# A decoder for up to 128 keys: mask in the keys and V, exponentials from the score banks, two row strips at once, a new order of a group's work

## The chip, the cores and the metric

The kernel runs on one core of one Trainium2 chip. The metric is the device time of one execution in microseconds (us), all data in fp32. Engines: PE (matrix products; PEld is its loading of the stationary operand), DVE (vector), ACT (scalar, activations), POOL (GpSimd), SP (issues DMA). Each has its own queue and works it in order; they wait for one another through semaphores.

## The reference, cut to what matters

B = 32 batches of S = 112 tokens of D = 256 channels, a context of 375 tokens per batch. Two layers. Layer 0 (attention with 1024 fixed keys, cross attention to the context with a bias, a soft mixture of 64 experts) isn't touched here. Layer 1 is the decoder:

```
# recurrent part (R)
xa = ln(x); xp = shift(xa)                     # the token before
k, v, r = (xa*rate + xp*(1-rate)) @ W.T        # for three rates and matrices
wkv = scan over the 112 tokens (log-sum-exp recurrence of k, v with decay w)
x1 = x + sigmoid(r) * wkv
xb = ln(x1); kc = square(relu(mix(xb) @ Wck.T))        # 1024 wide
x = ln(x1 + sigmoid(mix(xb) @ Wcr.T) * (kc @ Wcv.T))
# attention to the context (T), 16 heads of 16 channels
q, k, v = x @ Wq, ctx @ Wk, ctx @ Wv
scores = q k / 4;  scores[key number > lens[b]] = -1e6
x = ln(x + concat_heads(softmax(scores) @ v) @ Wo)
# linear layer with 4-bit block quantisation (T)
x = ln(x + quant(x) @ quant(weight).T + bias)
```

`lens` is 69 for every batch here, so at most 69 of the 375 keys count.

## The kernel before, in words

The program runs the layers one after the other: `attention_blocks`, `expert_block`, `change_block` (normalises layer 0, turns and quantises layer 1's weights, and writes a flag `short` that is 1 if all lengths lie in 1 to 128), then `decoder_block` twice, each under an `If` on the flag: label "short" for 128 keys and "full" for 375. Here the short one runs; its tiles carry `short_` in the profile.

The decoder works on groups of G = 4 batches, NG = 8 groups. One list of names, `order`, sets the order of a group's work; each engine goes through the same list (`run_in_order`) and does what its `program` has for each name. R names are the recurrent part, T names attention and linear layer. In turn g the R names are of group g and the T names of group g - 1: the first turn has R alone, seven turns (a loop) both, the last turn T alone. In the list `decoder_order` has made, the 16 score blocks s0 to s15 of a group (a "quad", four heads of one batch) stand at even slots, and everything else is put at a slot of its own.

Products go to PSUM banks (2 KB per partition) in rings: `to_act` (three banks that ACT empties), `to_dve` (three that DVE empties), `scores` (two, DVE). PE's `fill` waits until a bank has been emptied, the other engine's `drain` until it is full. Where a turn lacks names, `make_up` lets the rings skip their fills.

For one quad in T: POOL spreads q over the heads (`expand`, L1942: for each batch 8 heads x 112 columns, all others zero), so that PE can take the scores of one head with all 128 rows (`s`, L1579, two fp32 instructions per head). DVE adds the mask, scales, writes the result to SBUF and takes the minimum of the negated scores, one head at a time (L1854). ACT takes the exponentials in SBUF (`e`, L1707). PE turns them (`pt`, L1495), ACT copies that (L1623), PE multiplies with V and its column of ones (`av`, L1596), DVE divides by that column's sum (L1863, L1865). After four quads a batch goes on alone: catT, wo, statD, rstdD, normD, scale, xs, clip, quant, xqT, lin, statE, rstdE, normE, store. In R `rec0` to `rec17` are the recurrence on DVE (112 x 8 = 896 columns each), `kc` and `vc` the products with Wck and Wcv (L1503, L1513).

The list of names is read by all engines in the same way:

```
for name in order.names:
    group = group_ahead if name[0] == order.ahead else group_behind
    if group is not None:
        make_up()
        program(*head_of(name[2:]), group)
```

## Time and profile before

| what | us |
|---|---|
| median of 3 runs (3367.89 to 3380.3) | 3371.5 |
| the profiled execution | 3364.99 |
| its span, first to last instruction | 3361.3 |
| busy: PE / PEld | 2685.0 / 2207.4 |
| busy: DVE / ACT / POOL | 1877.5 / 1247.5 / 496.0 |

The page has the span in 40 slices of 84 us; the decoder is the last 17:

```profile
PE   6889888689999999999999526676767676767685
DVE  1223333356566666666566642757575858575745
PEclk9999998889999999999999867787878787879786
```

Each digit is the busy share of a slice in tenths, and PEclk the granted TensorE clock in tenths of full speed. Matrix instructions are pipelined: one's duration is longer than the distance to the next. An fp32 product stands twice in the trace, so a turn's 64 heads are 128 instructions. "Idle before" is the time the engine stood before a group of instructions, with what ended it.

### The profile page before, as it was taken

The page shows a single profiled execution, that of the slowest core. Times are in us where ns is not written, and L with a number is a line of the kernel's source. Part 1 is how long each engine was busy: PE and PEld are TensorE (multiplying, and loading weights), DVE is VectorE, ACT ScalarE, POOL GpSimd, SP SyncE. Part 2 cuts the span into 40 slices and gives each one's busy share as a digit, 9 for nine tenths or more (in the row PEclk, how much of TensorE's full clock was granted, in tenths as well). Part 3 has the DMA queues.
Part 4 walks back from the last instruction along what each step waited for, and adds up shares of the span by engine and source line. Part 5 has one row for each costly group of instructions (what it writes and reads, how often), then busy time and mean ns, then how long its engine had stood idle before and what let it go on. Part 6 is the DMA issues. An engine that isn't in the chain of part 4 may idle for free. (4 is left out here: it accounts for less than half of the span.)

```text
span 3361.3 us, 50377 instructions
## 1 busy us (share of the span) xinstructions
PE 2685.0 (80%) x14958; PEld 2207.4 (66%) x14958; DVE 1877.5 (56%) x4897; ACT 1247.5 (37%) x2861; POOL 496.0 (15%) x339
## 2 busy tenths in 40 slices
PE   6889888689999999999999526676767676767685
PEld 4666665478888888888888413555555565655564
DVE  1223333356566666666566642757575858575745
ACT  2223322254444444444444122434343434343432
POOL 0100001111111111111111002121212121212120
PEclk9999998889999999999999867787878787879786
DMA  5222321013322223332322330000000000000000
GB/s 134 60 59 59 81 63 49 26 45 81 89 70 70 70 80 81 81 80 78 92 70 72 90 65 9 5 14 5 13 5 13 5 13 5 13 5 13 5 8 7
DMA packets 170890, 158.23 MB, mean 47 GB/s; under 512 B 32866, under 2 KB 164460, under 8 KB 170764
## 3 DMA queue, kind: packets, MB, share of 16 engines
q1 hardware_dynamic: 166668, 153.29, 17.2%
q10 hardware_dynamic: 4096, 3.67, 0.4%
q14 instruction: 97, 0.79, 0.1%
q8 instruction: 29, 0.48, 0.1%
HBM read 82.44 MB, written 7.34 MB: 27 GB/s over the span
## 5 line engine op out<-in xcount | busy, mean ns | idle before, releaser
L899 PE MATMUL experts_bank<-experts_w,experts_slotsT 128*128 128x256 f32 x2048 | 479.1, 379 | 0.5 <-DMA experts_bias<-in_L_ffn_b 0.5
L899 PEld LDWEIGHTS experts_bank<-experts_w,experts_slotsT 128*128 128x128 f32 x2048 | 382.4, 190 | 52.2 <-DMA experts_bias<-in_L_ffn_b 0.9
L1043 DVE SCALAR_TENSOR_TENSOR mixed<-mixed,experts_rescale,experts_bank 112x257 f32<-112x257 f32 x512 | 234.4, 475 | 228.0 <-PE experts_bank L909 227.8
L909 PE MATMUL experts_bank<-experts_y,experts_combineT 128*112 128x257 f32 x1024 | 285.3, 384 | 4.7 <-DMA experts_y<-experts_y_mixed 3.9
L868 PE MATMUL experts_bank<-experts_phi,x2T 128*112 128x128 f32 x2048 | 250.9, 277 | 44.5 <-DMA experts_phi<-in_L_ffn_phi 30.4
L1707 ACT ACTIVATE short_probs<-short_probs,short_least 112x128 f32<-112x128 f32 x512 | 163.0, 389 | 304.2 <-DVE short_least L1854 304.2
L868 PEld LDWEIGHTS experts_bank<-experts_phi,x2T 128*112 128x112 f32 x2048 | 241.1, 181 | 52.6 <-issue 33.3
L1058 POOL TENSOR_TENSOR experts_dispatch<-experts_dispatch,experts_factors 112x1024 f32<-112x1024 f32 x48 | 112.0, 2361 | 1027.6 <-DVE experts_factors L1017 1027.6
L879 PE MATMUL experts_bank<-experts_dispatch,X 112*128 112x128 f32 x2048 | 260.1, 278 | 3.9 <-POOL experts_dispatch L1058 3.9
L879 PEld LDWEIGHTS experts_bank<-experts_dispatch,X 112*128 112x128 f32 x2048 | 255.0, 194 | 11.5 <-POOL experts_dispatch L1058 4.2
L1034 DVE TENSOR_TENSOR experts_y_mixed<-experts_bank,experts_bias 128x512 f32<-128x512 f32 x256 | 176.2, 688 | 112.8 <-PE experts_bank L899 99.5
L1596 PE MATMUL short_bank<-short_v_rows,short_probsT 128*112 128x17 f32 x1024 | 146.7, 279 | 94.0 <-ACT short_probsT L1623 92.2
L923 ACT ACTIVATE experts_slotsT<-experts_bank 128x512 f32<-128x512 f32 x256 | 152.9, 597 | 173.2 <-PE experts_bank L879 173.2
L1503 PE MATMUL short_bank<-short_work,x2T 128*128 128x448 f32 x448 | 197.1, 576 | 25.2 <-DVE short_work L1814 10.4
L1596 PEld LDWEIGHTS short_bank<-short_v_rows,short_probsT 128*112 128x112 f32 x1024 | 147.1, 225 | 104.3 <-ACT short_probsT L1623 95.9
L909 PEld LDWEIGHTS experts_bank<-experts_y,experts_combineT 128*112 128x112 f32 x1024 | 167.7, 179 | 33.2 <-DVE mixed L1043 5.9
L1854 DVE CUSTOM_DVE_ANT_0 short_probs<-short_bank,short_mask 112x128 f32<-112x128 f32 x512 | 118.4, 287 | 116.8 <-PE short_bank L1579 106.4
L1579 PE MATMUL short_bank<-short_kT,short_q_heads 128*112 128x128 f32 x1024 | 165.2, 315 | 11.8 <-ACTq L106 5.7
L1579 PEld LDWEIGHTS short_bank<-short_kT,short_q_heads 128*112 128x112 f32 x1024 | 152.7, 213 | 24.8 <-issue 19.7
L923 ACT ACTIVATE experts_combine<-experts_bank 112x512 f32<-112x512 f32 x128 | 76.4, 597 | 241.6 <-PE experts_bank L868 241.6
L651 DVE CUSTOM_DVE_ANT_0 attn_probs<-attn_scores,attn_key_scale 112x1024 f32<-112x1024 f32 x32 | 39.2, 1225 | 223.7 <-PE attn_scores L475 223.7
L947 ACT ACTIVATE experts_combine<-experts_combine,experts_minus_top 112x128 f32<-112x128 f32 x512 | 151.3, 386 | 0.5
(305 smaller groups left out, 4723.6 us busy)
## 6 DMA issues: line engine op xcount, KB each, us to landing
experts_y<-experts_y_mixed SPq DMA_DIRECT2D x1024, 64.0 KB, 2.0
...
attn_x_in<-in_x SPq DMA_DIRECT2D x8, 448.0 KB, 10.6
```

The costliest lines, as they stand in the source:

```text
L868: last = nc.tensor.matmul(bank[0:S, i * SLOTS:(i + 1) * SLOTS], x2T[:, k, b * S:(b + 1) * S], phi[:, k, :], start=(k == 0), stop=(k == DC ...
L879: last = nc.tensor.matmul(bank[:, i * SLOTS:(i + 1) * SLOTS], X2[:, b, k * P:(k + 1) * P], dispatch[:, b, :], start=True, stop=True)
L899: last = nc.tensor.matmul(bank[:, i * D:(i + 1) * D], slotsT[:, k, (2 * pair + i) % HELD, n, :], w[:, n, k, :], start=(k == 0), stop=(k == ...
L909: nc.tensor.matmul(outs.banks[j % 2][0:S, 0:D + 1], combineT[:, j, :], y[:, Y_HOME[j // 8], j % 8, :], start=True, stop=True).then_inc(out ...
L923: nc.scalar.activation(destination, source_of(bank), ACT.Copy).then_inc(ring.moved, 1)
L947: nc.scalar.activation(combine[:, b, :], combine[:, b, :], ACT.Exp, bias=minus_top[:, b:b + 1]).then_inc(combine_ready, 1)
L1034: tt(y_mixed[:, n, :, :], bank[:, :].rearrange("p (q e) -> p q e", q=2), bias[:, n, :].unsqueeze(1).to_broadcast([P, 2, D]), ALU.add).then ...
L1043: nc.vector.scalar_tensor_tensor(sums, sums, rescale[:, j:j + 1], outs.banks[j % 2][0:S, 0:D + 1], ALU.mult, ALU.add).then_inc(outs.moved, 1)
L1503: last = nc.tensor.matmul(bank[:, 0:source(c).free_size()], matrix[:, c, e * P:(e + 1) * P], source(c), start=(c == 0), stop=(c == DC - 1))
L1579: last = nc.tensor.matmul(bank[0:S, i * KEYS:(i + 1) * KEYS], q_heads[:, b % 2, head // HP, head % HP + i, :], kT[:, b % 2, head // HP, :] ...
L1596: last = nc.tensor.matmul(bank[0:S, n * (HD + 1):(n + 1) * (HD + 1)], probsT[:, t, n, :], v_rows[:, b % 2, t, first + n, :], start=(t == 0 ...
L1707: nc.scalar.activation(probs[:, h // 4 % 2, h % 4, :], probs[:, h // 4 % 2, h % 4, :], ACT.Exp, scale=-1.0, bias=least[:, h:h + 1]).then_i ...
```

## The change

It touches the short decoder, two small instructions ahead of it, and one wait of SP. What it does:

- q: `expand`, `qT` and `q_heads` go. ACT writes q twice from the bank, scaled by -1/4 for the heads of even and of odd number and by 0 for the others (`of_parity`, made in `change_block`), so that a strip of 32 rows holds one head's channels and 16 zeros.
- Scores: one name `s` now fills two banks, eight heads of a batch. Its products take 32 rows each, by turns from two strips of the array.
- Mask: DVE subtracts the first key's column from all keys and multiplies by the valid flags (`k`), which changes no softmax; V's rows and its column of ones are multiplied by a flag per key on ACT (`v`). The tile `mask` goes.
- DVE takes only the minimum, one reduction over a whole bank (four heads). ACT takes the exponentials straight from the score bank (`e`), which it then frees. Four score banks; two for each other ring.
- `av` covers the 16 heads of a batch in one bank, with one reciprocal and one product on DVE. `ctx` and `k` take one bank each instead of two.
- The order of names is a list written out, `SHORT_ORDER`.

The diff, cut to its core:

```diff
+            dve.wait_ge(pooled, 3)
+            norm_step.done(dve, nc.vector.tensor_reduce(weights.of_parity, weights.of_head.rearrange("p (h a) -> p a h", a=2), AX.X, ALU.add))
+            norm_step.done(dve, nc.vector.tensor_scalar(weights.of_parity, weights.of_parity, -float(HD) ** -0.5, None, ALU.mult))
...
+SHORT_ORDER = (
+    "R.statA0 R.statA1 R.normA T.keep R.rstdA T.ctx2 T.k1 T.s0 R.xaT0 R.xaT1 T.s1 R.mix0 T.e0 R.mix1 T.k2 R.change0 "
+    "T.e1 T.pt0 T.e2 T.s2 R.scan_max0 T.pt1 R.mix2 R.kvr0 R.kvr1 T.e3 R.scan_max1 R.kvr2 R.rec0 R.kvr3 T.e4 R.rec1 "
+    "R.kvr4 R.rec2 R.kvr5 T.pt2 T.pt3 R.soft_r T.s3 T.pt4 T.av0 R.exp_decay T.load2 R.scan_sum0 T.e5 R.scan_sum1 "
+    "R.log_sum T.e6 T.s4 T.e7 R.rec3 R.rec4 T.catT0 T.pt5 T.load3 T.e8 R.rec5 T.wo0 T.v2 T.rstdD0 T.v1 R.rec6 R.rec7 "
+    "T.statD0 R.exp_quad T.pt6 R.rec8 R.rec9 T.normD0 R.rec10 T.scale0 T.xs0 T.s5 R.rec11 R.scan_aa0 R.scan_aa1 "
+    "T.clip0 R.rec12 T.pt7 R.load1 T.pt8 T.e9 R.rec13 R.rec14 R.rec15 T.e10 T.ctx3 T.av1 T.e11 R.log_den T.pt9 R.ctx0 "
+    "R.rec16 T.quant0 R.rec17 T.pt10 R.exp_cost T.k3 T.catT1 R.wr0 T.xqT0 R.rstdB R.wr1 R.statB0 T.pt11 R.statB1 T.v3 "
+    "T.lin0 R.normB T.statE0 T.wo1 R.change1 T.s6 R.remix0 R.k0 R.remix1 R.xbT0 R.xbT1 T.statD1 T.e12 T.normD1 T.e13 "
+    "T.scale1 T.av2 T.pt12 R.kc0 T.rstdD1 R.kc1 R.gate0 T.xs1 R.kc2 T.rstdE0 T.normE0 R.kc3 R.kc4 T.clip1 R.gate1 "
+    "T.store0 R.kc5 T.quant1 T.s7 T.xqT1 T.catT2 T.lin1 T.e14 T.e15 T.wo2 T.statD2 T.pt13 T.statE1 T.normD2 T.rstdD2 "
+    "T.scale2 T.xs2 R.kc6 T.clip2 T.pt14 T.pt15 T.normE1 T.quant2 T.rstdE1 R.kc7 T.av3 T.xqT2 T.catT3 T.lin2 T.wo3 "
+    "T.statD3 T.normD3 T.scale3 T.statE2 R.soft_gate R.vc0 R.statC0 T.rstdD3 T.xs3 T.normE2 R.exp_gate T.clip3 "
+    "T.store1 T.rstdE2 T.quant3 R.vc1 R.statC1 R.v0 R.rstdC R.normC T.xqT3 T.lin3 R.x4T0 T.statE3 R.x4T1 T.rstdE3 "
+    "T.store2 R.ctx1 T.store3 R.q0 R.q1 T.normE3 R.load0"
+).split()
...
+        q_of = sb("q_of", [P, 2, DC, TOK])
+        ctxT = sb("ctxT", [P, 2, DC, KEYS])
+        key_number, valid_key, ones = sb("key_number", [P, 1]), sb("valid_key", [P, 2]), sb("ones", [P, HEADS])
...
+        probs, probsT = sb("probs", [S, 4, 4, KEYS]), sb("probsT", [ROWS, 2, QUADS, 4, S])
...
+        counts = (2, 2, 4)
+    else:
+        order = Order(decoder_order(NQ, QUADS, CHUNKS, HF), "R", fills | {"ctx": DC, "s": 1})
+        counts = (3, 3, 2)
...
+                        after_first(sp, norm_c.moments_ready, g, g * G)
...
+                    elif name == "s" and SHORT_KEYS:
+                        b = j // 2
+                        if j == 0:
+                            pe.wait_ge(to_act.moved, done(to_act, "q1", g))
+                        if j % 2 == 0:
+                            pe.wait_ge(to_dve.moved, done(to_dve, f"k{b}", g))
+                        two = [scores.fill() for n in range(2)]
+                        pe.wait_ge(scores.moved, two[1][1])
+                        for i in range(4):
+                            for n, (bank, empty) in enumerate(two):
+                                last = nc.tensor.matmul(bank[0:S, i * KEYS:(i + 1) * KEYS], q_of[strip(j, n), i % 2, i // 2, b * S:(b + 1) * S],
+                                                        kT[strip(j, n), b % 2, i // 2, :], start=True, stop=True)
+                                if i == 3:
+                                    last.then_inc(scores.full, 1)
+                    elif name == "pt" and SHORT_KEYS:
+                        pe.wait_ge(scores.moved, exps_of(j, g))
+                        turn(to_act, [probs[:, j % 4, i, :] for i in range(4)], S)
+                    elif name == "av" and SHORT_KEYS:
+                        later = max(f"v{j}", f"pt{4 * j + 3}", key=lambda part: done(to_act, part, 0))
+                        pe.wait_ge(to_act.moved, done(to_act, later, g))
+                        bank, empty = to_dve.fill()
+                        pe.wait_ge(to_dve.moved, empty)
+                        for quad in range(QUADS):
+                            for i in range(4):
+                                head = head_at(quad, i)
+                                last = nc.tensor.matmul(bank[0:S, head * (HD + 1):(head + 1) * (HD + 1)], probsT[:, j % 2, quad, i, :],
+                                                        v_rows[:, j % 2, 0, head, :], start=True, stop=True)
+                        last.then_inc(to_dve.full, 1)
...
+                    elif name == "q" and SHORT_KEYS:
+                        bank, filled = to_act.drain()
+                        act.wait_ge(to_act.full, filled)
+                        nc.scalar.activation(q_of[:, 0, j, :], all_tokens(bank), ACT.Copy, scale=weights.of_parity[:, 0:1])
+                        nc.scalar.activation(q_of[:, 1, j, :], all_tokens(bank), ACT.Copy, scale=weights.of_parity[:, 1:2]).then_inc(to_act.moved, 1)
...
+                    elif name == "v" and SHORT_KEYS:
+                        act.wait_ge(valid_ready, g * G + (j + 1))
+                        two_before(act, to_dve, lambda b: f"av{b}", j, g)
+                        only = valid_key[:, j % 2:j % 2 + 1]
+                        bank, filled = to_act.drain()
+                        act.wait_ge(to_act.full, filled)
+                        nc.scalar.activation(v_rows[:, j % 2, 0, :, HD], ones[:, :], ACT.Copy, scale=only)
+                        nc.scalar.activation(v_rows[:, j % 2, 0, :, 0:HD], bank[:, 0:D].rearrange("p (h e) -> p h e", e=HD), ACT.Copy,
+                                             scale=only).then_inc(to_act.moved, 1)
+                    elif name == "pt" and SHORT_KEYS:
+                        move(probsT[:, j // 4 % 2, j % 4, :, :].rearrange("p n s -> p (n s)"), lambda bank: bank[:, 0:4 * S])
+                    elif name == "e" and SHORT_KEYS:
+                        bank, filled = scores.drain()
+                        act.wait_ge(least_ready, g * NQ + (j + 1))
+                        act.wait_ge(scores.full, filled)
+                        for i in range(4):
+                            last = nc.scalar.activation(probs[:, j % 4, i, :], bank[0:S, i * KEYS:(i + 1) * KEYS], ACT.Exp, scale=-1.0,
+                                                        bias=least[:, 4 * j + i:4 * j + i + 1])
+                        last.then_inc(scores.moved, 1)
...
+                        step.raised(tt(valid[:, j % 2, :], position[:, :], weights.lens[:, batch].to_broadcast([P, KEYS]), ALU.is_le))
+                        dve.wait_ge(to_act.moved, done(to_act, *((f"v{j - 2}", g) if j >= 2 else (f"v{j + 2}", g - 1))))
+                        tt(valid_key[:, j % 2:j % 2 + 1], key_number[:, :], weights.lens[:, batch], ALU.is_le).then_inc(valid_ready, 1)
+                        step.settle(dve)
+                        bank, filled = to_dve.drain()
+                        two_before(dve, scores, lambda b: f"s{2 * (b) + 1}", j, g)
+                        dve.wait_ge(to_dve.full, filled)
+                        for e in range(DC):
+                            last = stt(kT[:, j % 2, e, :], bank[:, e * KEYS:(e + 1) * KEYS], bank[:, e * KEYS:e * KEYS + 1], valid[:, j % 2, :],
+                                       ALU.subtract, ALU.mult)
+                        last.then_inc(to_dve.moved, 1)
+                    elif name == "s" and SHORT_KEYS:
+                        for n in (2 * j, 2 * j + 1):
+                            dve.wait_ge(scores.full, g * NQ + (NQ + n + 1))
+                            hold(dve)
+                            nc.vector.tensor_reduce(least[:, 4 * n:4 * n + 4], scores.banks[n % 4][0:S, :].rearrange("s (h k) -> s h k", h=4),
+                                                    AX.X, ALU.min).then_inc(least_ready, 1)
+                    elif name == "av" and SHORT_KEYS:
+                        bank, filled = to_dve.drain()
+                        dve.wait_ge(to_dve.full, filled)
+                        heads = bank[0:S, 0:HEADS * (HD + 1)].rearrange("s (h e) -> s h e", h=HEADS)
+                        inverse = inv_sums[:, j * HEADS:(j + 1) * HEADS]
+                        step_t.done(dve, nc.vector.reciprocal(inverse, heads[:, :, HD]))
+                        tt(cat[:, j % 2, :].rearrange("s (h e) -> s h e", h=HEADS), heads[:, :, 0:HD],
+                           inverse.unsqueeze(2).to_broadcast([S, HEADS, HD]), ALU.mult).then_inc(to_dve.moved, 1)
...
+                        if SHORT_KEYS and (j >= 1 or not (isinstance(g, int) and g == 0)):
+                            dve.wait_ge(to_dve.moved, done(to_dve, f"lin{(j - 1) % G}", g if j >= 1 else g - 1))
...
```

## Rows read from the trace of the kernel before

**Rows 1.** Windows: us; PE, PEld, DVE, ACT, POOL busy (x count); PEclk; DMA share; GB/s.

```profile
1962.00:2102.25 140.25, 65.29 (x208) 40.33 (x209) 49.95 (x89) 31.43 (x51) 22.95 (x17) 0.70 0.09 14
...
2166.88:2330.65 163.77, 116.77 (x600) 92.22 (x599) 108.74 (x336) 65.06 (x162) 35.53 (x26) 0.79 0.03 10
...
3235.00:3361.30 126.30, 79.13 (x429) 67.28 (x427) 63.76 (x272) 38.27 (x120) 17.91 (x14) 0.66 0.02 7
```

**Rows 2.** In order of time, the first turn: start, us, engine, line, what [idle before].

```profile
1994.74 1.09 DVE L1761 TENSOR_TENSOR short_work<-short_decayed,short_decay 128x896 f32<-128x896 f32 x1 [7.34 <-ACT short_soft_r L1630]
...
2027.96 1.09 DVE L1801 TENSOR_TENSOR short_work<-short_work,short_quad 128x896 f32<-128x896 f32 x1 [1.02 <-ACT short_quad L1678]
...
2040.12 2.48 DVE L1814 SCALAR_TENSOR_TENSOR short_work<-short_change,x2T,short_padded 128x448 f32<-128x448 f32 x4 [4.36 <-POOL short_change L1919]
...
2083.98 0.69 DVE L1738 TENSOR_TENSOR short_x<-short_bank,short_gate 112x512 f32<-112x512 f32 x1 [5.46 <-PE short_bank L1513]
...
2088.26 1.38 DVE L1102 TENSOR_SCALAR short_x<-short_x,short_momentsC,short_rstdC 112x256 f32<-112x256 f32 x4 [0.34 <-ACT short_rstdC L1096]
...
2099.05 2.04 PE L1579 MATMUL short_bank<-short_kT,short_q_heads 128*112 128x128 f32 x8 [2.65 <-POOL short_q_heads L1942]
```

**Rows 3.** In order of time, PE, a turn of the loop and the end.

```profile
2331.16 1.54 PE L1596 MATMUL short_bank<-short_v_rows,short_probsT 128*112 128x17 f32 x8
...
2338.23 1.04 PE L1579 MATMUL short_bank<-short_kT,short_q_heads 128*112 128x128 f32 x8
...
2387.65 4.69 PE L1503 MATMUL short_bank<-short_work,x2T 128*128 128x448 f32 x12
...
2392.18 0.36 PE L1495 MATMUL short_bank<-ident,short_xs 112*128 112x112 f32 x2
...
2392.37 0.87 PE L1596 MATMUL short_bank<-short_v_rows,short_probsT 128*112 128x17 f32 x8
...
2393.09 0.42 PE L1495 MATMUL short_bank<-ident,short_ctx_rows 128*128 128x128 f32 x2
...
2394.90 13.98 PE L1513 MATMUL short_bank<-x2T,short_quad 128*112 128x256 f32 x64
...
2492.97 0.63 PE L1495 MATMUL short_bank<-ident,short_xs 112*128 112x112 f32 x2 [11.45 <-DVE short_xs L1889]
...
3337.40 0.58 PE L1495 MATMUL short_bank<-ident,short_cat 112*128 112x112 f32 x2
```

**Rows 4.** By line, one turn (2166.88 to 2330.65): busy us, mean ns | idle before.

```profile
L1854 DVE CUSTOM_DVE_ANT_0 short_probs<-short_bank,short_mask 112x128 f32<-112x128 f32 x64 | 14.8, 287 | 12.0 <-PE short_bank L1579 10.6 <-DVE short_work L1794 0.3 <-DVE short_p L1274 0.3
...
L1863 DVE RECIPROCAL short_inv_sums<-short_bank 112x4 f32<-112x4 f32 x16 | 2.9, 180 | 7.8 <-PE short_bank L1596 7.8
...
L1865 DVE TENSOR_TENSOR short_cat<-short_bank,short_inv_sums 112x64 f32<-112x64 f32 x16 | 3.6, 224 | 0.6
...
L1263 DVE TENSOR_REDUCE short_amax<-short_p 112x8 f32<-112x256 f32 x4 | 1.7, 420 | 0.1
...
L1738 DVE TENSOR_TENSOR short_x<-short_bank,short_gate 112x512 f32<-112x512 f32 x2 | 1.4, 692 | 11.4 <-PE short_bank L1513 11.4
...
L1707 ACT ACTIVATE short_probs<-short_probs,short_least 112x128 f32<-112x128 f32 x64 | 20.4, 389 | 37.8 <-DVE short_least L1854 37.8
...
L1623 ACT ACTIVATE short_ctxT<-short_bank 128x128 f32<-128x128 f32 x8 | 1.8, 267 | 0.3 <-PE short_bank L1495 0.3
...
L1942 POOL TENSOR_TENSOR short_q_heads<-short_qT,x2T 128x896 f32<-128x896 f32 x8 | 13.7, 1732 | 7.9 <-DVE short_least L1854 4.3 <-ACT short_qT L1623 3.6
```

**Rows 5.** In order of time, DVE beside POOL in the loop.

```profile
2425.56 4.57 DVE L1102 TENSOR_SCALAR short_x<-short_x,short_momentsE,short_rstdE 112x256 f32<-112x256 f32 x1 [0.51 <-ACT short_rstdE L1096]
...
2426.65 3.33 POOL L1942 TENSOR_TENSOR short_q_heads<-short_qT,x2T 128x896 f32<-128x896 f32 x2
...
2482.40 3.90 DVE L1272 TENSOR_SCALAR short_xs<-short_xs 112x256 f32<-112x256 f32 x1
...
2193.86 1.73 DVE L1278 SCALAR_TENSOR_TENSOR short_rounded<-short_p,short_xs 112x256 f32<-112x256 f32 x1
```

117 lines of the change are left out of this document (96 added, 21 removed).

## The prediction

> **What bounds the kernel now.** I read the busy time by stage first. The last stage before the end is the decoder, from 1962 us on: a turn of its own for the first group's R layer, seven turns in which the R layer of one group stands beside the T layer of the one before, and a turn with T alone. A turn of the seven takes 163.8 us (six windows of that length, 2166.88 to 3149.50, of which the first stands in [rows 1]), and in it no engine is full: PE 116.8, DVE 108.7, ACT 65.1, POOL 35.5 us. So the period is set by waits between engines that each work in order, and the reader is to see which. The view of PE in order of time shows one: PE stands 11.45 us before the turned `xs` because DVE is late with it [rows 3]. DVE in turn is held by POOL: a normalisation of 112x256 takes 4.57 us while POOL spreads q over the heads beside it, and a clip of 112x256 just ahead of that `xs` takes 3.90 us [rows 5]; four undisturbed ones of the first turn take 1.38, 0.35 each [rows 2]. And PE's clock falls in its pauses: eight products with V take 1.54 us in one place and 0.87 in another [rows 3], which are the two levels (1.2 and 2.4 GHz); the mean granted clock of a turn is 0.79 [rows 1].
>
> The attention and the experts ahead of the decoder, 1962 us, are untouched, but for two small DVE instructions in the block between. Every gain has to come from the 1399 us of the decoder.
>
> **The change, part by part, for one of the seven turns.** PE at its upper level needs, by start-to-start times [rows 3]: 448 columns 4.53 us for 12, 0.378 each; 256 columns 13.98 for 64, 0.218; scores 1.04 for 8 less 0.16 of tail, 0.11; products with V 0.72 for 8, 0.09; turnings 0.19 for 2, 0.095. Each fp32 product stands as two instructions. That is 64 x 0.378 + 128 x 0.218 + (128 + 32) x 0.11 + 128 x 0.09 + 120 x 0.095 = 24.2 + 27.9 + 17.6 + 11.5 + 11.4 = 92.6 us, before and after: the number of matrix instructions doesn't change, the scores only go from all rows to strips of 32. If two strips run at once the 128 score instructions may fall from 14.1 to 7; if not they stay. I take 14.1, the row of the same instruction.
>
> DVE: POOL's spreading of q is gone, 13.7 us of POOL [rows 4], and with it DVE's stalls, (4.57 - 0.35) + (3.90 - 0.35) = 7.8 us [rows 2, 5]. The mask-add-and-minimum, 64 times, 14.8 us [rows 4], becomes 16 reductions over 512 columns of a bank. No such row exists; below it is a reduction of 256 columns, 0.42 us, above it twice that; a 512-column bank operation takes 0.692 [rows 4], and I take 0.69: 11.0, saves 3.8. Normalising the heads goes from 16 reciprocals and 16 products (2.9 + 3.6) to 4 of each on four times the columns, some 4 x 0.65 = 2.6, saves 3.9. The keys keep their size; mask and the new flag per key are both small. DVE comes to 108.7 - 7.8 - 3.8 - 3.9 = 93 us.
>
> ACT: the 64 exponentials take 20.4 us [rows 4]; from a bank instead of SBUF I take the same, the row of the same function; the other end is two thirds of it, since a 128-column copy from a bank lasts 0.27 us against its 0.39 [rows 4]. q is written twice (+1.1), the flag column of V is new (4 small ones). ACT stays near 66 us and sets nothing.
>
> **The order, followed once round.** The R layer's chain decides, since T's pieces are put into its gaps. Piece one, from the first statistics to the start of `rec17`, in the new order on DVE: statistics and norm 3.4; two keys 2.0; s0 to s5 of two reductions each, 6 x 1.4 = 8.4; three mixes of two, 6 x 0.62 = 3.7; seventeen `rec` and six half scans at 1.09, 25.1 [rows 2]; of T av twice, wo, statD, normD, scale, xs, clip and quant of one batch, some twenty instructions of 0.17 to 0.65 us, 7.1: together 49.7 us. Between them DVE waits, by my estimate from the same rows: 0.5 for the root, 0.6 for POOL's difference, 0.9 for kvr0, 4.1 before `rec0` (kvr4 and kvr5 are 8 x 0.378 on PE after the last mix, and two copies of 0.54 on ACT; it stood 7.34 us there when nothing was put between [rows 2]), 1.2 for av0, 0.3 for wo0, 1.1 at the logarithm and the exponential of the denominator: 8.7. exp_quad (3.2 us of ACT) is hidden by scale0, xs0 and s5, 3.4 us of DVE; without that cover it would cost its whole length. Piece one: 58.4.
>
> Piece two, `rec17` to the second mixing: 12.2 us in the first turn, 2027.96 to 2040.12 [rows 2]; k3, lin0, statE0, wo1 and s6 (4 us) fit into its waits for PE, ACT and POOL. Sum 70.6.
>
> Piece three is PE's: from the remix to the last product with Wcv the order puts on it kc 32 x 0.378, gate 16 x 0.218, Wcv 64 x 0.218, s7 1.8, pt12 to pt15 1.5, av2 and av3 64 x 0.09, k0 0.9, xqT and catT of two batches 0.8, lin and wo four times 0.87: 12.1 + 3.5 + 14.0 + 1.8 + 1.5 + 5.8 + 0.9 + 0.8 + 3.5 = 43.9 us. DVE has some 25 us of work meanwhile. wo3 hangs on av3's way through DVE and ACT and stands ahead of Wcv; I let xqT2 and lin2 cover it. Sum 114.5.
>
> Piece four: the last gated sum, statistics, root and norm took 5.7 us in the first turn, 2083.98 to 2088.26 + 1.38 [rows 2], then lin3, statE3 and normE3, 2.0, before the next statistics. x4T, q and s0 run on PE beside these and the next turn's statistics; s0 comes 8 us after normC, when DVE has just done k1. Sum 122.2.
>
> What POOL keeps (35.5 - 13.7 = 21.8 us) still stalls DVE: 1.73 us in one place [rows 5], where a reduction of the same size takes 0.42 [rows 4]. Three of these in pieces one and two are 4 us. A turn takes 126 us.
>
> Seven turns save 7 x (163.8 - 126) = 265 us. The first turn has R alone, up to the first scores at 2099.05 [rows 2]: the same chain, I count nothing; fewer T names stand between its fills, so up to 8 us may go. The turn with T alone, 126.3 us [rows 1], 120 from q on: PE's T work at the upper level is 14.1 + 64 x 0.095 + 11.5 + lin and wo 7.0 + three batches' keys and values 5.1 + small turnings 2 = 46 us, at its stretch's granted clock of 0.66 [rows 1] 70 us, less 3 us of the last chain, and then that chain, from the last catT to the end, 3361.3 - 3337.4 = 24 [rows 3]: 91 us; saves 29. Sum 294. The profiled execution is 3365.0 us (span 3361.3), 6.5 under the median of 3371.5. 3371.5 - 294 = 3078 us.
>
> New waits: x3's load on SP's queue now also waits for the moments of C, 2 us after vc1; behind it on SP stand only context loads, whose tiles are two batches ahead. `wo` on DVE waits for lin of the batch before, which the order puts ahead. The rings to ACT and to DVE have two banks instead of three: PE waits for a bank if ACT is in a 1.2 us row of exponentials; that is not in the sum and is a rival.
>
> **Rivals.** (a) *The array empties at each change between whole-array products and strips.* The eight products with V last 0.87 us, but the next work begins 0.72 us after their start [rows 3]: 0.15 us is in flight at the end of a burst. Sixteen changes a turn that wait for it cost 2.4 us, 19 over eight turns: 3097. No run here has strips, so nothing speaks for or against it yet. The Trainium skill states this in TensorEngine Tiling (Array Packing), section Tiling Modes: changing the tiling mode, not merely the tile, drains the engine.
>
> (b) *DVE becomes the bound.* If PE's wait in piece three is filled better than I let it, a turn is DVE's 93 plus the waits of piece two, 5, and POOL's stalls, in all some 108: 7 x 56 + 40 = 432 saved, 2940. For it: PE at 92.6 would fit. Against it: `rec0` waits for kvr5 and Wcv's 14 us stand in one row.
>
> (c) *In-order waits take the place of the old ones.* DVE's idle time of now, 163.8 - 108.7 = 55, stays, since two banks tie PE to ACT, and only DVE's work shrinks: 93 + 55 = 148, plus the last turn at half its saving: 7 x 16 + 15 = 127, 3245. For it: today's idle time is of this kind. Against it: the two long pauses had POOL and DVE's stalls behind them, which go.
>
> (d) *Slower: PE stays at 1.2 GHz.* Short bursts through two banks and strips leave PE no long stretch; its 92.6 us become 185, above today's 163.8, so 7 x 21 = 150 more, 3515 with the last turn about equal. It decides from a mean clock of 92.6 / 163.8 = 0.57 down. For it: 0.66 in the T-only stretch. Against it: the clock is at 0.79 with PE 71% busy [rows 1], and the new order leaves PE less idle.
>
> That the new branch isn't taken can be left out: the lines with the names of the short decoder carry all of the decoder's time.
>
> **How the numbers follow.** Forecast 3078: 0.46; (a) 0.16; (b) 0.18; (c) 0.13; (d) 0.05; no change to speak of 0.02. About 0.5%, 17 us, is what a measurement of this kernel can tell from no change. Faster: 0.93; within: 0.02; slower: 0.05. The forecast's own range is a turn of 118 to 134 us, 3022 to 3134. The range reaches to 2955, into (b), and to 3220, which is short of (c) with its full price; left out are (d), the no-change case and parts of (b) and (c), 0.2.
>
> **What would show it.** Right: a turn of some 126 us by the distance of the exp_quad rows; no q_heads row; DVE's worst 112x256 instruction under 2 us; a 512-column reduction near 0.69 us; PE's clock above 0.79; `rec0` with a wait of about 4 us for kvr5; PE without pauses from the remix to Wcv. Wrong: a PE clock under 0.7, PE waiting for banks that ACT empties, the score strips slower than 0.11 us each, or a turn above 140 us.

## The result, and the profile after

The changed kernel takes 3088.0 us in the median of four runs (3081.3 to 3094.2); the kernel before, run beside it, 3372.7. The ratio is 0.9154, 95% interval 0.9128 to 0.9180: 285 us less. The forecast was 3078. The profiled execution of the changed kernel is the slowest of its four, 3094.2 us with a span of 3092.2, so 269 us of span separate the two traces read here.

They went where the sum had put them, turn by turn. From the first scores of the first loop turn to those of the last turn, seven turns, the trace before has 1144 us and the one after 903: 163.5 and 129.0 a turn, 242 us in all, where 265 were forecast (37.8 a turn). The turn with T alone, from its first scores to the end, fell from 118.1 to 91.2 us: 27 saved, 29 forecast. The first turn, from its first statistics to the first scores (2099.05 in [rows 2]), fell from 130.0 to 119.8, but began 9.4 us later behind a later load of x3, so nothing of it is left; the first statistics of the decoder lie between 1968.2 and 1979.0 us in the kernels run here, whatever was edited.

A steady turn and the last turn, by windows as in [rows 1] (us; busy time and instruction counts of PE, PEld, DVE, ACT, POOL; PEclk, the granted clock; DMA share; GB/s):

```profile
2395.30:2525.02 129.72, 112.82 (x600) 86.55 (x600) 93.19 (x201) 64.95 (x165) 21.80 (x18) 0.80 0.04 11
...
3002.00:3092.20 90.20, 58.87 (x380) 48.35 (x374) 42.36 (x116) 32.99 (x111) 3.10 (x4) 0.69 0.02 6
```

DVE and POOL stand where they were forecast (93 and 21.8). PE does not: it is busy 112.8 us, hardly less than before the change, and its clock is no higher than before, 0.80 after 0.79. What shrank is the time in which PE does nothing: 163.8 - 116.8 = 47 us before, 129.7 - 112.8 = 17 now.

The new groups by line, one turn, which answer to [rows 4] (busy us, mean ns of one | idle before):

```profile
L1844 ACT ACTIVATE short_probs<-short_bank,short_least 112x128 f32<-112x128 f32 x64 | 17.8, 392 | 0.0
L1660 PE MATMUL short_bank<-short_kT,short_q_of 32*112 32x128 f32 x128 | 10.5, 310 | 0.3 <-ACT short_q_of L1823 0.3
L2025 DVE TENSOR_REDUCE short_least<-short_bank 112x4 f32<-112x512 f32 x16 | 10.2, 681 | 1.7 <-PE short_bank L1660 1.6
```

The reduction over a bank was taken at 0.69 us and lasts 0.68; the exponential out of a bank lasts 392 ns where it lasted 389 out of SBUF.

DVE in order of time, one turn from its first statistics to the next turn's, beside [rows 2] and [rows 5] (start, us, engine, line, what [idle before]):

```profile
2351.39 0.75 DVE L1084 BATCH_NORM_STATS2 short_statsA<-short_x_in 112x6 f32<-112x256 f32 x2 [2.82 <-issue]
...
2372.49 1.09 DVE L1920 TENSOR_TENSOR short_work<-short_decayed,short_decay 128x896 f32<-128x896 f32 x1 [4.25 <-ACT short_soft_r L1757]
...
2380.07 0.26 DVE L2032 RECIPROCAL short_inv_sums<-short_bank 112x16 f32<-112x16 f32 x1 [3.04 <-PE short_bank L1675]
...
2410.15 1.09 DVE L1960 TENSOR_TENSOR short_work<-short_work,short_quad 128x896 f32<-128x896 f32 x1
...
2421.83 1.28 DVE L1973 SCALAR_TENSOR_TENSOR short_work<-short_change,x2T,short_padded 128x448 f32<-128x448 f32 x2 [1.76 <-POOL short_change L2115]
...
2446.07 2.48 DVE L1277 TENSOR_SCALAR short_p<-short_xs 112x256 int32<-112x256 int32 x1
...
2481.10 0.75 DVE L1084 BATCH_NORM_STATS2 short_statsA<-short_x_in 112x6 f32<-112x256 f32 x2 [2.84 <-issue]
```

Piece one (statistics to `rec17`) is 58.8 us, piece two (to the remix) 11.7. PE in the same turn, beside [rows 3]:

```profile
2398.98 1.01 PE L1569 MATMUL short_bank<-ident,short_probs 112*128 112x112 f32 x4 [5.15 <-ACT short_probsT L1750]
...
2400.21 6.02 PE L1675 MATMUL short_bank<-short_v_rows,short_probsT 128*112 128x17 f32 x32
...
2414.24 1.03 PE L1587 MATMUL short_bank<-x2T,short_xqT 128*112 128x256 f32 x4
2415.10 1.03 PE L1587 MATMUL short_bank<-short_xo,short_catT 128*112 128x256 f32 x4
2416.06 1.13 PE L1660 MATMUL short_bank<-short_kT,short_q_of 32*112 32x128 f32 x16
2417.12 1.16 PE L1638 MATMUL short_bank<-short_ctxT,short_xk 128*128 128x128 f32 x8
...
2418.93 3.32 PE L1675 MATMUL short_bank<-short_v_rows,short_probsT 128*112 128x17 f32 x32
...
2423.24 4.69 PE L1577 MATMUL short_bank<-short_work,x2T 128*128 128x448 f32 x8 [0.56 <-DVE short_work L1973]
...
2451.80 2.04 PE L1587 MATMUL short_bank<-x2T,short_xqT 128*112 128x256 f32 x4
2453.64 1.91 PE L1587 MATMUL short_bank<-short_xo,short_catT 128*112 128x256 f32 x4
2455.34 14.73 PE L1587 MATMUL short_bank<-x2T,short_quad 128*112 128x256 f32 x64
...
2473.64 1.78 PE L1587 MATMUL short_bank<-x2T,short_xqT 128*112 128x256 f32 x4 [2.50 <-ACT short_xqT L1750]
```

Three things are to be seen. The same 32 products with V take 6.0 us at 2400 and 3.3 at 2419: PE's two levels, the lower one behind a pause of 5.15 us (granted clock 0.51 and 0.50 in the 16 us from 2395.30). The score strips, 16 instructions from 2416.06 to 2417.12, take 1.06 us, 0.066 each where 0.11 was taken. And Wcv's row of 64 ends at 2469.9, 48.1 us after the remix began; piece four from there to the next statistics takes 11.2.

### The profile page after: what moved, and what is told of

Read it like the earlier page. It is cut to its first block and busy times, and to the rows that moved or that the text cites. A ratio compares the mean times of both kernels' runs of the same rounds, so it can differ in the third digit from the quotient of the medians.

```text
span 3092.2 us, 48875 instructions
## 1 busy us (share of the span) xinstructions
PE 2650.3 (86%) x14958; PEld 2151.0 (70%) x14958; DVE 1751.4 (57%) x3811; ACT 1244.7 (40%) x2877; POOL 387.2 (13%) x278
## 5 line engine op out<-in xcount | busy, mean ns | idle before, releaser
L1058 POOL TENSOR_TENSOR experts_dispatch<-experts_dispatch,experts_factors 112x1024 f32<-112x1024 f32 x48 | 112.0, 2364 | 1030.6 <-DVE experts_factors L1017 1030.6
L1577 PEld LDWEIGHTS short_bank<-short_work,x2T 128*128 128x128 f32 x448 | 88.8, 205 | 93.2 <-issue 73.0
L923 ACT ACTIVATE experts_combineT<-experts_bank 128x448 f32<-128x448 f32 x128 | 67.9, 543 | 194.2 <-PE experts_bank L887 194.2
L1844 ACT ACTIVATE short_probs<-short_bank,short_least 112x128 f32<-112x128 f32 x512 | 142.2, 393 | 4.9 <-DVE short_least L2025 4.7
L475 PE MATMUL attn_scores<-attn_kT,attn_xT 128*112 128x512 f32 x256 | 128.3, 648 | 5.8 <-ACT attn_xT L575 5.8
```

The lines of the kernel that those rows point to most:

```text
L475: last = nc.tensor.matmul(bank[0:S, h * BANK:(h + 1) * BANK], xT[:, c, j * S:(j + 1) * S], kT[:, c, h * BANK:(h + 1) * BANK], start=(c == ...
L923: nc.scalar.activation(destination, source_of(bank), ACT.Copy).then_inc(ring.moved, 1)
L1577: last = nc.tensor.matmul(bank[:, 0:source(c).free_size()], matrix[:, c, e * P:(e + 1) * P], source(c), start=(c == 0), stop=(c == DC - 1))
L1844: last = nc.scalar.activation(probs[:, j % 4, i, :], bank[0:S, i * KEYS:(i + 1) * KEYS], ACT.Exp, scale=-1.0, bias=least[:, 4 * j + i:4 * ...
```

## The experiments

All are edits of the changed kernel; their code is shown abridged. The table sets the runs side by side: median us; ratio to the kernel before with its interval; a steady turn by the windows with PE's busy time in it, the rest, and PE's granted clock. The last turn, with T alone, is not in the table: it takes 91 us in the changed kernel and with x3 early, 117 in the old sequence and 93 to 104 in the others, so a median shows less than seven times what a turn gained.

| run | median | ratio | turn | PE busy | rest | clock |
|---|---|---|---|---|---|---|
| before | 3372.7 | 1 | 163.9 | 116.8 | 47.2 | 0.79 |
| changed | 3088.0 | 0.9154 (0.9128-0.9180) | 129.7 | 112.8 | 16.9 | 0.80 |
| POOL spreads again | 3150.7 | 0.9344 (0.9320-0.9369) | 136.5 | 112.1 | 24.4 | 0.81 |
| one strip at a time | 3122.7 | 0.9266 (0.9241-0.9291) | 133.5 | 118.4 | 15.1 | 0.79 |
| old sequence | 3414.4 | 1.0119 (1.0091-1.0147) | 170.7 | 120.1 | 50.6 | 0.75 |
| x3 early | 3085.0 | 0.9146 (0.9123-0.9168) | 127.5 to 129.8 | 110.0 to 112.9 | 17 | 0.83 to 0.80 |
| rec0's wait | 3075.4 | 0.9130 (0.9114-0.9145) | 126.3 | 108.5 | 17.8 | 0.85 |
| written out | 3063.3 | 0.9082 (0.9067-0.9098) | 123.0 | 105.1 | 17.9 | 0.88 |
| bias on DVE | 3062.6 | 0.9101 (0.9083-0.9119) | 122.5 to 129.6 | 105.3 to 112.4 | 17.2 | 0.87 to 0.82 |
| rec0, other order | 3092.5 | 0.9180 (0.9164-0.9196) | 130.1 | 109.2 | 20.9 | 0.84 |
| pt7 nine times | 3077.3 | 0.9145 (0.9111-0.9179) | 126.2 | 110.0 | 16.2 | 0.86 |
| three edits | 3053.6 | 0.9047 (0.9028-0.9065) | 122.1 or 124.1 | 105.6 or 108.2 | 16 | 0.86 or 0.85 |
| three, pt7 13 times | 3047.9 | 0.9047 (0.9023-0.9072) | 122.3 or 124.0 | 108.0 or 109.6 | 14.4 | 0.89 or 0.88 |
| three, pt5 and pt7 | 3059.6 | 0.9075 (0.9051-0.9099) | 122.9 | 112.0 | 10.9 | 0.89 |

**POOL spreads again.** On POOL, behind each second pair of scores:

```
+ elif name == "s" and j % 2 == 1:
+     for c in range(DC):
+         nc.gpsimd.tensor_tensor(spread_to, q_of[:, 0, c, ...] over the heads, of_head, ALU.mult)
```

> The changed kernel, with POOL's spreading put back as extra work on a tile that nobody reads: two products of 128x896 behind each second score pair, eight a turn, as the kernel before had them (13.7 us of POOL a turn). Theory A (DVE's stalls beside POOL were a part of the old turn, 7.8 us, and DVE is on the path in pieces one and two, where six of the eight now stand): a turn goes from 129.7 to about 136, eight times 6 is 48, time near 3136 us, and an instruction of 112x256 on DVE beside one of them takes 4 us or more. Rival B (the stalls cost nothing where the new order has other work in the gaps): under 15 us more, 3088 to 3103.

Measured 3150.7 us, 63 more, a turn of 136.5: theory A in the turn, and over its 48 us in time, since the turn with T alone grew too, from 91.2 to 100.3. The turn by windows:

```profile
2411.74:2548.28 136.54, 112.14 (x600) 85.44 (x600) 97.11 (x201) 64.94 (x164) 36.34 (x26) 0.81 0.04 11
```

DVE and POOL in order of time:

```profile
2512.03 2.47 DVE L1975 SCALAR_TENSOR_TENSOR short_work<-short_change,x2T,short_padded 128x448 f32<-128x448 f32 x4 [4.19 <-POOL short_change L2117]
...
2531.50 4.25 DVE L1913 TENSOR_TENSOR_SCAN short_work<-short_work 128x448 f32<-128x448 f32 x2
...
2508.45 1.68 POOL L2139 TENSOR_TENSOR short_spread_to<-short_q_of,x2T 128x896 f32<-128x896 f32 x1 [0.18 <-POOL short_spread_to L2139]
2510.31 1.68 POOL L2117 TENSOR_TENSOR short_change<-short_padded 128x896 f32<-128x896 f32 x1 [0.18 <-POOL short_spread_to L2139]
```

DVE's busy time rises by 3.9 us, as at 2531.50, where two scans beside POOL take 4.25 us. The rest is mainly a queue: `change` on POOL, which the mixes wait for, now stands behind two spreads, and DVE waits 4.19 us for it where it waited 0.30. The predicted sign, an instruction of 112x256 of 4 us, did not show; the stalls fell on others. Against the 285 us, the spreading, at the places that this run gave it, is worth 63 in the new sequence.

**One strip at a time.** The same products, ordered by strip:

```
- for i in range(4):
-     for n, (bank, empty) in enumerate(two):
+ for n, (bank, empty) in enumerate(two):
+     for i in range(4):
```

> The changed kernel, with the eight score products of a pair issued strip by strip: four of one strip of 32 rows, then four of the next, instead of alternating; nothing else changes. Theory A (two strips run at once: 16 instructions in 1.06 us, 0.066 each against 0.109 for whole-array scores before): the 16 go to about 1.75 us at the upper level, 128 of them a turn from 10.0 to 14; a turn grows by 1 to 2 us where PE is on the path (s6 and s7), time 3096 to 3104. Rival B (0.066 is what a product of 32 rows costs in any order): rows stay at 1.06 and the time within 6 us of 3088.

PE in order of time, the same place in a turn as 2416.06 above:

```profile
2415.15 1.66 PE L1660 MATMUL short_bank<-short_kT,short_q_of 32*112 32x128 f32 x16
```

The 16 take 1.66 us instead of 1.13 with nothing else changed, so two strips do run at once. The starts of single instructions say how: alternating, they start in pairs 0.006 us apart, behind the first pair a pair every 0.109; strip by strip each starts 0.109 after the one before, but for a few where one strip gives way to the next. The cost was 35 us, two to four times the expected 8 to 16: PE's busy time rose by 5.5 us a turn and the turn by 3.8, and the turn with T alone went from 91.2 to 100.9.

**The old sequence of names, with the new operations.**

```
- SHORT_ORDER = ("R.statA0 R.statA1 R.normA T.keep R.rstdA T.ctx2 T.k1 T.s0 ...
+ SHORT_ORDER = ("T.s0 T.keep T.load2 T.load3 T.k1 T.e0 T.v1 R.statA0 R.statA1 ...
```

> The changed kernel, with the new operations in the old sequence of names: each score pair where the first of its two fills stood, each product with V where the fourth of its four stood, each key where the first of its two stood, mask and expand left out. Theory A (the order gave the larger part: in-order waits such as PE's for the turned xs stay in the old sequence): DVE loses 16 us of work and stalls, the waits stay, a turn is about 147 us, and the time near 3088 + 8 x 17 = 3224 us (3180 to 3260). Rival B (the operations gave it: without POOL's stalls and with less work on DVE the old order would do as well): a turn of 129 to 134, 3088 to 3125.

Measured 3414.4 us: slower than the kernel before by 1.2%, beyond theory A's range, with the new operations all in place. Windows:

```profile
2506.73:2677.38 170.65, 120.05 (x602) 88.76 (x602) 91.79 (x200) 65.38 (x164) 22.41 (x18) 0.75 0.03 9
```

and DVE in order of time:

```profile
2577.19 0.26 DVE L2032 RECIPROCAL short_inv_sums<-short_bank 112x16 f32<-112x16 f32 x1 [14.25 <-PE short_bank L1675]
...
2587.98 0.69 DVE L1897 TENSOR_TENSOR short_x<-short_bank,short_gate 112x512 f32<-112x512 f32 x1 [5.83 <-PE short_bank L1587]
```

DVE's work fell to 91.8 us and its waits rose to 79. Part of that is how the old sequence had to be filled: 32 products with V now stand in one row where four rows of eight stood, and DVE waits 24.9 us a turn for them (7.8 in the kernel before); the scores come in pairs of fills, and DVE waits 13.0 us for them (10.5 before). Were the 24.9 us taken off whole, the turn would be 146, and 18 of the 34 us would be the operations'; with the 13.0 off as well it would be 133, and 31. So the run shows that the operations give nothing in the old sequence filled in this way. It does not show how the 34 us divide between operations and order, since what the filling costs can't be told from what the order costs.

**x3 early.** A tile of its own for the sum, so that the load no longer waits for Wcv:

```
- x1_sum = x3_in
+ x1_sum = sb("x1_sum", [S, G, D])
- sp.wait_ge(to_dve.moved, done(to_dve, "vc1", g - 1))
- after_first(sp, norm_c.moments_ready, g, g * G)
+ after_first(sp, x1_summed, g, g)
```

> The changed kernel, with x1_sum in a tile of its own, so that the load of the next group's x3 waits only for x1_sum on POOL and not for the last product with Wcv and the moments of C. Theory A (the first statistics of a turn wait 2.8 us for that load, and they begin the chain of the turn): the wait goes, a turn shrinks by 2.8, seven turns by 20, time near 3068 us. Rival B (the next thing that is late, PE's way over q to the first scores or the root of A behind x4T on ACT, comes at the same time): the wait of the first statistics goes but the turn shrinks by under 0.8 us, time 3082 to 3088.

Both missed: B's time came, but not its mechanism, as the wait did not go. DVE and SP in order of time:

```profile
2475.33 0.75 DVE L1084 BATCH_NORM_STATS2 short_statsA<-short_x_in 112x6 f32<-112x256 f32 x2 [2.82 <-issue]
...
2540.41 0.33 SPq L1547 DMA_DIRECT2D short_x_in<-x  x1
```

The load for the next turn now goes out 65 us into the turn, 65 us ahead of the statistics that read it, where in the changed kernel it went out 8 us ahead of them; and the wait of 2.8 us is still there, to the hundredth. It was never the load. The time, 3085.0, can't be told from 3088.0.

**Written out.** The seven turns as straight code:

```
- with engine.Fori(0, NG - 1) as g:
+ for g in range(NG - 1):
      turn(g + 1, g + 1, g)
```

> The changed kernel, with the seven turns of the short decoder written out one after the other instead of a loop; nothing else changes. Theory A (the 2.8 us that DVE stands before the first statistics of a turn with x3 long there is its jump back to the head of the loop): that wait goes, six or seven times 2.8, time near 3069 us. Rival B (code that is run once has to be fetched as well): waits for nothing that the profile shows appear within the turns, time 3085 us or more.

Theory A: 3063.3 us, 25 less. Windows, and DVE at the turn's edge:

```profile
2386.39:2509.36 122.97, 105.09 (x600) 79.38 (x600) 92.63 (x201) 64.42 (x164) 21.93 (x18) 0.88 0.04 13
```

```profile
2466.84 0.74 DVE L1088 BATCH_NORM_STATS2 short_statsA<-short_x_in 112x6 f32<-112x256 f32 x2
...
2471.10 1.38 DVE L1106 TENSOR_SCALAR short_xn<-short_x_in,short_momentsA,short_rstdA 112x256 f32<-112x256 f32 x4 [2.10 <-ACT short_rstdA L1100]
```

The statistics follow the last instruction of the turn before without a wait, so the 2.8 us were the turn of the loop itself on DVE. The Trainium skill gives a branch some 51 ns and a compare-and-branch 108 ns (Advanced Engine Details and Errata, Control Flow Timing). The loop's own compare-and-branch on DVE is in the trace of the changed kernel with 0.06 us; the price of the turn at this place is 2.8 us, and the measurement decides. DVE's trace has nothing between that branch (2477.94) and the head of the loop (2480.99), so what fills the time is not shown. But 1.6 of the 2.8 come back at once, at the norm of A, which now waits 2.10 us instead of 0.5. The turn is nevertheless 6.8 us shorter, and the whole of it is PE's busy time, 112.8 to 105.1 with its clock at 0.88; the time in which PE waits is even 1 us longer. Seven such turns would be 47 us and the median fell by 25: the turn with T alone, whose instructions this edit leaves as they were, takes 97.5 us instead of 91.2, with PE busy 66.5 instead of 59.9 at a clock of 0.63 instead of 0.70.

**rec0's wait.** `rec0` waits for kvr1, `rec2` for kvr3, the half scans for kvr5, which is what they overwrite or read:

```
- dve.wait_ge(to_act.moved, done(to_act, "kvr5", g))      # j == 0
+ dve.wait_ge(to_act.moved, done(to_act, "kvr1", g))
```

> The changed kernel, with rec0 on DVE waiting only for kvr1, rec2 for kvr3 and the half scans of the sum for kvr5; the order is untouched. Theory A (the wait of 4.2 us before rec0 stands on the turn's path): it goes, a turn shrinks by some 4 us, eight of them, time near 3055 us. Rival B (it is one face of a longer chain: exp_decay stands on ACT behind kvr5, pt2, pt3 and soft_r, and s3 and av0 on PE behind kvr5): DVE begins rec0 some 4 us earlier and then waits as much longer at s3, av0 or the scans, time 3078 to 3090. I hold B for likelier.

3075.4 us, 13 less than the changed kernel with intervals that overlap: between the two theories, 2.6 us short of B's range. DVE in order of time:

```profile
2486.70 1.29 DVE L2029 TENSOR_REDUCE short_least<-short_bank 112x4 f32<-112x512 f32 x2 [2.52 <-PE short_bank L1660]
...
2490.20 0.26 DVE L2036 RECIPROCAL short_inv_sums<-short_bank 112x16 f32<-112x16 f32 x1 [2.21 <-PE short_bank L1675]
```

As B had it, the wait of 4.25 us is gone and 2.5 of it stand before s3; but the turn is 3.4 us shorter, again with PE's busy time down (4.3) and its waiting a little up.

**rec0, other order.** The relaxed waits, and the names from kvr2 to `rec3` so ordered that R's chain goes first:

```
- R.kvr2 R.rec0 R.kvr3 T.e4 R.rec1 R.kvr4 R.rec2 R.kvr5 T.pt2 T.pt3 R.soft_r T.s3 T.pt4 T.av0 R.exp_decay ...
+ R.kvr2 R.rec0 R.kvr3 T.e4 R.rec1 R.rec2 T.s3 R.kvr4 R.exp_decay R.kvr5 R.scan_sum0 T.pt2 R.soft_r R.scan_sum1 ...
```

> The changed kernel, with the relaxed waits of the run without rec0's wait and, in the sequence of names from kvr2 to rec3, s3 ahead of kvr4, exp_decay ahead of kvr5 and the half scans of the sum ahead of pt2, pt3 and soft_r. Theory A (what rec0's wait cost is the chain of the R layer from kvr1 over rec2, exp_decay and the scans to log_sum, which the order put behind T's work): the chain runs 4 to 6 us a turn earlier, a turn is 124 to 126 us, time 3040 to 3060 us. Rival B (PE, with 113 us busy of a turn, sets the pace and the gain is given back behind remix): 3075 us or more.

Theory A fell: 3092.5 us, the same as the changed kernel and 17 more than the relaxed wait in the old order. DVE:

```profile
2508.30 0.26 DVE L2036 RECIPROCAL short_inv_sums<-short_bank 112x16 f32<-112x16 f32 x1 [6.21 <-PE short_bank L1675]
```

The scans come earlier and av0 later, and DVE stands 6.21 us before it. The moved wait did not vanish behind the remix, as B had it; it came back at the next product that PE owes DVE. PE is busy 3.6 us less a turn than in the changed kernel, at a clock of 0.84, and the turn is no shorter: a higher level alone does not shorten it.

**Bias on DVE.**

```
- nc.gpsimd.tensor_tensor(x5[:, 0, :], x5[:, 0, :], weights.lin_bias[0:S], ALU.add).then_inc(x5_biased, 1)
+ tt(x5[:, 0, :], x5[:, 0, :], weights.lin_bias[0:S], ALU.add).then_inc(x5_biased, 1)    # ahead of the clip
```

> The changed kernel, with the addition of the bias to x5 (four times 112x256, 0.76 us each on POOL) moved to DVE, ahead of the clip. Theory A (the clip of 2.5 us and the ones around it are held by POOL beside them; 4.0 and 2.5 us of DVE a turn at the two lines would be 1.4 and 1.7 without it): DVE's busy time goes from 93.0 to about 91.3 with 1.7 us of additions in it, a turn shrinks by 0.5 to 1.5 us, time 3076 to 3084 us. Rival B (the batch's chain from scale to xqT is off the path but for the last batch): time within 4 us of 3088.

3062.6 us, 25 less, twice the most that A had room for. DVE's busy time went to 91.6 as A said. The surprise is in the windows of two neighbouring turns:

```profile
2252.92:2382.54 129.62, 112.39 (x600) 85.41 (x600) 91.63 (x205) 65.34 (x164) 18.99 (x14) 0.82 0.04 11
2382.54:2505.06 122.52, 105.31 (x600) 80.33 (x600) 91.64 (x205) 65.23 (x164) 19.01 (x14) 0.87 0.04 12
```

The same instructions with the same DVE, ACT and POOL time take 129.6 us in one turn and 122.5 in the next; the difference of 7.1 is PE's busy time alone, 112.4 and 105.3, at granted clocks of 0.82 and 0.87. DVE meets it as longer waits for PE's products: the two turns run alike for 57 us, and then DVE waits more at one product after another, 3.66 us instead of 0.84 before the first scan of the next turn. PE's level is part of what sets a turn. That the small edits act in good part by where they let it fall is likely from PE's busy time in the table, but no run set the level by itself.

**pt7 nine times**, to test that by adding work to PE where it stands 5.15 us:

```
- turn(to_act, [probs[:, j % 4, i, :] for i in range(4)], S)
+ turn(to_act, [probs[:, j % 4, i, :] for i in range(4)], S, 9 if j == 7 else 1)
```

> The changed kernel, with the four transposes of pt7 on PE issued nine times over (32 more, about 3.6 us at the upper level), in the place where PE stands 5.2 us before pt8 at the lower level of its clock (granted 0.50 from 2396 to 2412 us). Theory A (a turn is PE's time at the granted clock, 112.8 us, and some 17 us in which it waits; the clock falls where PE stands still): PE keeps the upper level there, the 32 products with V behind it go from 6.0 us to about 3.3 and the keys and turnings after them by 2 more; a turn is 3 to 5 us shorter in spite of 32 more instructions, time 3048 to 3064 us. Rival B (what sets the clock is something else, or the path there is DVE's): granted clock there stays near 0.50, a turn as before or up to 2 us longer, 3085 to 3105 us.

The changed kernel's first 16 us of a turn, and then the run's, counted alike from exp_quad:

```profile
2395.30:2403.30 8.00, 4.32 (x24) 4.32 (x24) 7.48 (x16) 7.33 (x16) 0.72 (x1) 0.51 0.00 0
2403.30:2411.30 8.00, 7.30 (x37) 6.55 (x37) 7.68 (x12) 4.14 (x9) 0.00 (x0) 0.50 0.13 33
```

```profile
2389.10:2397.10 8.00, 5.54 (x45) 5.29 (x44) 7.47 (x16) 7.74 (x17) 0.72 (x1) 0.85 0.00 0
2397.10:2405.10 8.00, 6.02 (x29) 4.97 (x29) 7.71 (x13) 3.62 (x7) 0.00 (x0) 0.50 0.11 33
2405.10:2515.28 110.18, 98.44 (x564) 73.74 (x565) 77.69 (x175) 53.47 (x142) 21.33 (x17) 0.89 0.04 11
```

PE of that run in order of time:

```profile
2386.66 3.67 PE L1569 MATMUL short_bank<-ident,short_probs 112*128 112x112 f32 x36 [0.22 <-ACT short_v_rows L1835]
...
2393.49 4.92 PE L1675 MATMUL short_bank<-short_v_rows,short_probsT 128*112 128x17 f32 x32
```

In the trace theory A holds in the size of the turn: 32 more instructions, and PE is busy 2.8 us less, the turn 126.2 instead of 129.7. Its place is not quite as said: the clock is 0.85 instead of 0.51 in the first 8 us but falls again before the products with V end (4.92 us, not 3.3), and the rest of the turn goes at 0.89 where the changed kernel had 0.84. In time it is not settled, and A's 3048 to 3064 did not come: four runs lie at 3070 to 3079 with a clock of 0.90 over the span, two at 3102 and 3103 with 0.89, the changed kernel's own, and the interval overlaps nearly all of the changed kernel's.

**Three edits together** (written out, rec0's wait, bias on DVE), then with pt7 13 times, then with pt5 six times as well.

> The changed kernel with three of the edits together: turns written out, rec0's wait relaxed in the old order, the bias added on DVE. Alone they measured 24.7, 12.5 and 25.4 us below the changed kernel. Theory A (three separate waits, each ahead of PE): the gains add up, 63 us, time near 3025 us and a turn near 116. Rival B (each of them mostly lets the same cold stretch of PE keep the upper level, so the second and third find little left; granted clock 0.87 to 0.88 in the runs of one alone): 3045 to 3065 us, a turn of 121 to 123.

> The three edits together (turns written out, rec0's wait relaxed, bias on DVE), and the four transposes of pt7 issued thirteen times over (48 more, about 5.2 us at the upper level) where PE stands 5.6 us at the lower level before pt8 in that kernel. Theory A (what is left of a turn is PE's time at the granted clock, and the cold stretch from pt8 to wr0 goes): the 32 products with V fall from 6.0 us to 3.3, the turn from 123 to 117 or 118, time near 3010 us (2995 to 3025). Rival B (DVE's chain from s5 to rec17 sets that stretch, with PE early enough either way): the granted clock rises, but the turn stays at 121 to 124, time 3040 to 3060.

> As the run with the three edits and thirteen pt7, and pt5 issued six times over as well (20 more transposes, some 2.2 us), where PE stands 2.1 us before wo0 and its clock has fallen since the first products with V. Theory A (PE's time at the granted clock): s4, wo0 and the values behind it go at the upper level, 2 to 3 us less than with pt7 alone, time 2990 to 3010. Rival B (DVE sets that stretch, or the extra transposes hold wo0 up): as with pt7 alone or up to 2 us a turn longer.

Rival B's time came each time: 3053.6, 3047.9 and 3059.6 us. A turn of each:

```profile
2380.01:2504.07 124.06, 108.22 (x600) 82.02 (x600) 92.28 (x205) 64.43 (x165) 18.80 (x14) 0.85 0.05 13
```

```profile
2373.51:2497.52 124.01, 109.58 (x647) 82.88 (x646) 92.26 (x205) 64.24 (x164) 18.81 (x14) 0.88 0.04 13
```

```profile
2377.02:2499.92 122.90, 111.96 (x670) 86.17 (x669) 91.53 (x205) 64.47 (x164) 18.82 (x14) 0.89 0.05 13
```

The gains of one alone, 25, 13 and 25 us, add to 63; together they give 34. What the edits share can be read from the granted clock: the stretch at the lower level around the first products with V is 17 us long in the changed kernel's turn, 10 in each of the three runs of one, and 14 in the turn of 124.1 us of all three; the one before pt8 goes from 17 to 14 in all four. A turn stops at 122 to 124 whatever is added: with pt5 and pt7 PE waits only 10.9 us a turn and the clock is at 0.89, and the turn is no shorter than with the loop written out alone, so PE's level does not seem to set it there any more. What does was not tested. The three edits are the version that beats both kernels: 0.9047 of the kernel before, by the medians 1.1% below the changed kernel, with an interval clear of that one's. The repeated transposes on top of them changed nothing that can be measured.

## Why the prediction was right, and where it was not

- **The size and the sign.** 294 us were forecast from the median, 285 came; the turn was put at 126 and is 129.7. The likeliest case and its own range (118 to 134 a turn) held. That DVE loses the work and the stalls named, and that PE's waits are filled by the new order, is what the traces show; that the sum comes so near is in part luck, as the pieces say.
- **DVE's work.** 93 us forecast, 93.2 measured; its terms too (reductions 11.0 against 10.2, exponentials on ACT 20.4 against 17.8). POOL's 21.8 is exact.
- **Piece one**, 58.4 forecast, 58.8 measured, by two misses that cancel: DVE works 46.6 us in it, not 49.7, and waits 12.2, not 8.7. av0's wait is 3.04 us, not 1.2, since its 32 products go at the lower level (5.6 us, not 3.3), and wo0's 1.0, not 0.3. `rec0`'s wait, 4.1 against 4.25, was read well. Whether it is 4 us of the path stays open: without it the turn lost 3.4, but 2.5 of the wait came back at s3 and PE's waiting did not fall, and with the order moved for it the gain was gone.
- **Piece two**, 12.2 against 11.7.
- **Piece three**, 43.9 against 48.1, is the first step that failed. It was worked out at the upper level without pauses. PE begins the products with Wck 1.4 us after the remix does, has pauses of 0.3 to 1.5, and falls to the lower level twice: the first 8 products with Wck take 4.5 us, not 3.0, and around 2452 lin2 takes 1.84 us to the next start and wo3 1.70, not 0.87. "PE without pauses from the remix to Wcv" is wrong. The miss is larger than it looks: av2 and k0, 3.8 us of the sum's 43.9, ran ahead of the remix (2418.93 and 2417.12), so what was left of the sum, 40.1, took 48.1.
- **Piece four**, 7.7 against 11.2, is the second: the 2.8 us that DVE needs to turn the loop were in no row that the sum used, and PE's 2.5 before lin3 [its row is the last of PE above] were not foreseen.
- **POOL's stalls**, +4 in pieces one and two, were the allowance that hid half of these two misses, and that is luck: DVE's seven lengthened instructions of a turn, some 5.7 us (an estimate, each against the shortest of its line and shape), all lie in piece three, between 2427 and 2467, where PE sets the pace. The worst 112x256 instruction beside POOL is 2.48 us, not under 2; moving the bias away gave 25 us, though most of it through PE.
- **A sign of being wrong came**, and the sum had no term for it: PE waiting for a bank that ACT empties. PE's longest pause of the turn, the 5.15 us before pt8, is that wait. `to_act` has two banks, pt6 and pt7 fill them, and ACT empties them only behind exp_quad, for which it waits on DVE:

```profile
2395.30 3.19 ACT L1799 ACTIVATE short_quad<-short_quad 128x3584 f32<-128x3584 f32 x1 [2.50 <-DVE short_quad L1941]
2398.40 0.96 ACT L1750 ACTIVATE short_probsT<-short_bank 128x448 f32<-128x448 f32 x2
```

  DVE does not stand meanwhile (busy 7.48 and 7.68 us of each 8 from 2395.30), so the pause costs nothing on DVE there; PE's clock is at 0.51 and 0.50 in these 16 us. A third bank was not tried.
- **The median.** The sum compared the old median with the new one; in the traces the seven turns gave 242, not 265, and the last one 27, where 29 were forecast. That last figure leans on the clock: two edits that leave this turn's instructions alone (rec0's wait, written out) have it at 96.7 and 97.5 us, not 91.2.
- **What bounds the kernel.** "The period is set by waits between engines that each work in order" fits what the old sequence showed when it was put back: new operations, 79 us of DVE's waits, 1.2% slower than before. The forecast had given POOL's and DVE's relief their own part of the saving; with the old sequence, filled as it had to be, they are worth nothing, and the run that gave POOL its spreading back shows that its removal is worth 63 us in the new one. What the mask in the keys, the exponentials from the banks and the larger reductions give singly was not tested.
- **PE's time**, taken as 92.6 us at the upper level, is the term that was mis-sized for the whole turn: 112.8 busy at a clock of 0.80. The sign named, "above 0.79", was met by a hundredth and meant nothing.
- **Rival (a), the drain at strip changes,** was kept apart from the forecast, and its mechanism is there. Into the strips, wo to scores, four products with Wo last 0.96 us where the four with lin ahead of them last 0.86 (2414.24, 2415.10, 2416.06), 0.10 more; single starts give 0.09 more behind the first pair and 0.09 more at the way out: 0.28 for each of eight blocks, 2.2 us a turn, against the rival's 2.4. The Trainium skill's rule that a change of the tiling mode drains the engine (TensorEngine Tiling (Array Packing), Key Properties) agrees with the trace. The drain does not show as a loss because strips at once pay it back: 16 instructions one after the other would take 16 x 0.109 = 1.74 us and take 1.06; 0.68 less a block, less the 0.10 on the way in, is 4.6 us a turn at the upper level. The time by itself does not tell (a) from the forecast, as 3088 lies between 3078 and 3097; the rows and the run strip by strip do.
- **(b)** was right that PE's waiting would be filled, down to 17 us, and wrong that DVE would then be the bound (its 108 us is also 6 more than its terms, 93, 5 and 4, add up to); **(c)** and **(d)** did not come.
